# Second K part: VectorE block transposes and 512-byte DMA runs in place of TensorE transposes

## What was changed

The eight key units of the second part are no longer turned by TensorE. VectorE turns each in 32 x 32 blocks into one of two 1 MB buffers, one for each batch row (a part of `V` and the first slot of the weight ring). When the four units of a batch row are there, SyncE issues 16 transfers that carry them to `kT`; each writes 32 partitions, four heads and a run of 128 floats (512 bytes). So that these runs are whole, the units of this part take every fourth context row as their stationary operand, and not 128 neighbouring ones. The copy of value unit 24 waits for the first move, the score of head group 4 for its own. The weight loads 14 to 17 are issued earlier, the weight item for ring slot 0 and the mask after the second move, and the warm-up products at the start are 63 of 73 columns where they were 33 of 140.

```diff
-WARM = [("first", 33), ("norm4", 5), ("turn4", 3), ("soft2", 9), ("pv2", 1), ("lo", 3), ("move", 2), ("norm5", 5), ("turn5", 3), ("rank", 2)]
+WARM = [("first", 63), ("norm4", 5), ("turn4", 3), ("soft2", 9), ("pv2", 1), ("lo", 3), ("move", 2), ("norm5", 5), ("turn5", 3), ("rank", 2)]
 K_FIRST = TILES
+MOVES = 16
+MOVED = TILES
...
-        ACT_SPLIT_AFTER = {4: (13,), 18: (16,), 21: (17,)}
-        DVE_SPLIT_AFTER = {14: (14, 15), 18: (16,), 21: (17,)}
+        ACT_SPLIT_AFTER = {4: (13,), 17: (16,), 18: (17,)}
+        DVE_SPLIT_AFTER = {14: (14, 15), 18: (16,), 19: (17,)}
...
+        k_blocks = {2: vraw[:, 0:SLOT], 3: ring[:, 0, :]}
...
         def turned(n):
 
-            return key_of(n // 4 - 3) if n % 4 == 1 else None
+            k = key_of(n // 4 - 3) if n % 4 == 1 else None
+            return k if k is not None and k < MOVED else None
+
+        def moved(u):
+
+            return key_of(u) is not None and key_of(u) >= MOVED
...
+            def move_keys(m):
+
+                sp.wait_ge(s["k_turned"], 4 * m + 4 - MOVED)
+                g, b = 4 * (m // 2), m % 2
+                for i in range(4):
+                    src = k_blocks[m][S * i:S * i + S, :].rearrange("p (g j n) -> p j g n", g=4, j=4)
+                    for j in range(4):
+                        sp.dma_start(kT[S * j:S * j + S, g:g + 4, b, P * i:P * i + P], src[:, j])\
+                          .then_inc(s[f"k_in{m}"], 16)
...
             sp.dma_start(rw_t[:, :], rw_d).then_inc(s["rw_in"], 16)
+            for i in range(14, 18):
+                load_raw(i)
             for i in range(4, 9):
                 load_item(i)
-                if i == 6:
-                    load_raw(14)
-                    load_raw(15)
                 if i == 7:
...
-            load_raw(16)
-            load_raw(17)
-            for i in range(9, ITEMS - 8 + SLOTS):
+            for i in range(9, ITEMS - 9 + SLOTS):
                 load_item(i)
-            sp.wait_ge(s["kT_psum"], KUNITS)
+            for m in range(2, 4):
+                move_keys(m)
+            sp.wait_ge(s["k_in3"], 16 * MOVES)
+            load_item(ITEMS - 9 + SLOTS)
             for g in range(4):
                 sp.dma_start(nmask[S * g:S * g + S, :], mask_d).then_inc(s["mask_in"], 16)
...
-                    chi, clo = (v[:, 512 * kc + P * c:512 * kc + P * c + P] for v in hi_lo["c", b])
+                    chi, clo = (v[:, 512 * kc:512 * kc + 512] for v in hi_lo["c", b])
+                    if moved(u):
+                        chi, clo = (v.rearrange("p (m c) -> p c m", c=4)[:, c] for v in (chi, clo))
+                    else:
+                        chi, clo = (v[:, P * c:P * c + P] for v in (chi, clo))
...
-            warm("first", 7, kn[:, 0, 0:256].bitcast(BF16), 140)
+            warm("first", 7, kn[:, 0, 0:256].bitcast(BF16), 73)
...
-            pe.wait_ge(s["kT_ready"], KUNITS)
+            pe.wait_ge(s["kT_ready"], MOVED)
             pe.wait_ge(s["qTx_ready"], 8)
...
+                    if g == 4:
+                        pe.wait_ge(s[f"k_in{2 + b}"], 16 * MOVES)
                     pe.matmul(bank(SBANKS[k % 3]), qTx[:, g, b, :], kT[:, g, b, :],
                               start=True, stop=True).then_inc(s["sx_done"], 1)
...
                         ins.then_inc(s["kn_ready"], 1)
+                        if moved(u - 1):
+                            dve.wait_ge(s["kn_ready"], v + 1)
+                            if v == 12:
+                                dve.wait_ge(s["item_used"], I_XO)
+                            dve.transpose(k_blocks[v // 4].rearrange("p (m r c) -> p c m r", c=4, r=S)[:, v % 4],
+                                          kn[:, v % 3, :].rearrange("p (m r) -> p m r", r=S)).then_inc(s["k_turned"], 1)
...
                         if k >= 3:
-                            act.wait_ge(s["kT_psum"], k - 2)
+                            act.wait_ge(s["kT_psum"], min(k - 2, MOVED))
+                        if k - 3 >= MOVED:
+                            act.wait_ge(s["k_turned"], k - 2 - MOVED)
...
+                        if v == 8:
+                            act.wait_ge(s["k_in2"], 16 * MOVES)
                         act.activation(V[:, v // TILES, v % TILES, :], unit_bank(u), ACT.Copy)\
                            .then_inc(s["v_ready"], 1)
```

More of the change, by code:

```diff
@@ L88 @@
 qsq_done qms_ready rq_ready qn_ready qnT_psum qTx_ready
-kv_unit_done kraw_ready kms_ready kms_eps rk_ready kn_ready kT_psum kT_ready v_ready
+kv_unit_done kraw_ready kms_ready kms_eps rk_ready kn_ready kT_psum kT_ready k_turned k_in2 k_in3 v_ready
 sx_done pmax_ready pexp_done pn_ready ptx_psum ptx_ready ox_done otx_ready
```

## The program it belongs to

```python
# B=2, Q=32 latents, CTX=512 rows, H=32 heads, KVH=8, HD=128
k = rmsnorm((ctx @ Wk.T).reshape(B, CTX, KVH, HD))    # 1024 x 1024
v = (ctx @ Wv.T).reshape(B, CTX, KVH, HD)             # 1024 x 1024
q = rmsnorm((layernorm(x) @ Wq.T).reshape(B, Q, H, HD))
scores = q @ k.T / sqrt(HD) + mask                    # needs k with HD on partitions
out = softmax(scores) @ v @ Wo.T
x = x + out
```

## The kernel as it stood

| | |
|---|---|
| time, median of 3 | 240.83 us |
| profiled execution, its own time | 242.2 us |
| its span | 240.3 us |
| TensorE busy | 230.8 us (96%) |
| VectorE busy | 112.7 us (47%) |
| ScalarE busy | 114.6 us (48%) |
| TensorE, 128.0 to 147.3 us of the span | busy 19.30 of 19.30 us |
| VectorE, the same stretch | busy 5.51 us |
| ScalarE, the same stretch | busy 13.63 us |
| DMA, the same stretch | 1% of its time |
| VectorE block transpose, 128 x 512 f32 (L894; L1042 writes with a stride) | 711 ns; 1056 ns |
| one load of the mask (32 rows of 2 KB), from issue to landing | 1.9 us |

### Its profile

How to read it: one execution, slowest core, us unless ns; L and a number is a source line. 1 busy time by engine, 2 the same in 40 slices (tenths; PEclk the granted TensorE clock), 3 DMA queues, 4 the chain that set the end, 5 groups by cost and what they waited for, 6 DMA issues and landing times.

```text
span 240.3 us, 4424 instructions
## 1 busy us (share of the span) xinstructions
PE 230.8 (96%) x1725; PEld 156.1 (65%) x1725; DVE 112.7 (47%) x331; ACT 114.6 (48%) x320; POOL 29.5 (12%) x49
## 2 busy tenths in 40 slices
PE   5999999999999999999898999999999999999993
PEld 5878767778544465733486888875776767755551
DVE  1989816635496320624242420015562726066862
ACT  4579243745751241534389853135566566401210
POOL 1000011233202020331222330000000000000000
PEclk9999999999999999999999999999999999999999
DMA  6999948918798999989990001005999000013000
GB/s 210 363 399 421 419 179 274 382 49 344 262 338 326 426 428 419 423 271 386 420 390 8 0 4 44 0 0 174 390 422 380 40 0 0 3 38 140 5 3 22
DMA packets 12357, 52.86 MB, mean 220 GB/s; under 512 B 1264, under 2 KB 4720, under 8 KB 7344
## 3 DMA queue, kind: packets, MB, share of 16 engines
q1 hardware_dynamic: 11824, 51.72, 56.4%
q10 hardware_dynamic: 512, 0.85, 1.0%
HBM read 52.44 MB, written 0.13 MB: 219 GB/s over the span
## 4 chain that ended last, share of the span: by engine, by line
PE 82%; DMA 9%; DVE 3%; ACT 3%; issue 2%; DVEq 0%; ACTq 0%
PE ps L366 35%; DMA ring<-in_items 7%; PE ps L670 6%; PE ps L651 6%; PE ps L627 5%; PE ps L418 4%; PE ps L518 4%; PE ps L606 3%; PE ps L568 3%; PE ps L661 3%; PE ps L375 3%; PE ps L395 2%; DMA kT<-in_kv 2%; PE ps L640 2%; PE ps L727 1%
## 5 line engine op out<-in xcount | busy, mean ns | idle before, releaser
L366 PE MATMUL ps<-wsp,cts 128*128 128x512 f32 x372 | 93.2, 400 | 0.0
L366 PEld LDWEIGHTS ps<-wsp,cts 128*128 128x128 f32 x372 | 67.8, 188 | 16.4 <-issue 2.1
L1013 DVE CUSTOM_DVE_ANT_0 r<-ps,kn 128x512 f32<-128x512 f32 x16 | 11.1, 691 | 29.2 <-PE ps L651 29.2
L770 DVE TENSOR_SCALAR kn<-kn,sc 128x128 f32<-128x128 f32 x64 | 13.9, 281 | 13.7 <-POOL sc L1331 13.7
L1280 ACT ACTIVATE r<-r,sc 128x512 f32<-128x512 f32 x16 | 11.6, 724 | 16.1 <-DVE sc L1013 16.1
L1132 ACT ACTIVATE ksq<-kn 128x128 f32<-128x128 f32 x64 | 19.0, 298 | 0.5
L1137 ACT ACTIVATE V<-ps 128x512 f32<-128x512 f32 x16 | 9.3, 594 | 16.6 <-PE ps L366 16.6
L670 PE MATMUL ps<-r,V 128*128 128x128 f32 x128 | 17.0, 277 | 0.1
L1331 POOL TENSOR_TENSOR sc<-sc 128x4 f32<-128x4 f32 x16 | 16.6, 1038 | 1.3
L651 PE MATMUL ps<-kT,r 128*128 128x512 f32 x32 | 16.5, 603 | 0.0
L670 PEld LDWEIGHTS ps<-r,V 128*128 128x128 f32 x128 | 15.5, 192 | 0.5 <-ACT r L1289 0.5
(11 more groups left out here) (227 smaller groups left out, 297.3 us busy)
## 6 DMA issues: line engine op xcount, KB each, us to landing
ring<-in_items SPq DMA_DIRECT2D x32, 1024.0 KB, 9.0
lastw<-in_l1w SPq DMA_DIRECT2D x5, 1024.0 KB, 11.9
kT<-in_kv SPq DMA_DIRECT2D x9, 256.0 KB, 7.1
V<-in_ctx SPq DMA_DIRECT2D x2, 1024.0 KB, 9.9
kT<-in_kv SPq DMA_DIRECT2D x4, 512.0 KB, 10.5
lastw<-in_items SPq DMA_DIRECT2D x2, 1024.0 KB, 7.5
r<-in_fb SPq DMA_DIRECT2D x1, 1408.0 KB, 5.8
V<-in_kv SPq DMA_DIRECT2D x2, 512.0 KB, 9.8
```

The costliest lines, as they stand in the source:

```text
L366: mm = pe.matmul(unit_bank(u), a, w, start=(kc == 0 and q == 0), stop=(kc == KC - 1 and q == 2))
L770: ins = dve.tensor_scalar(cols, cols, rk[v % 2][:, g:g + 1], None, ALU.mult)
```

## A guess before measuring

TensorE was taken to set the time where the change acts: 3.5 us of turnings and a 0.74 us wait go, 4.2 us, less an estimated 1 us stall, leaving 3.2 us. Predicted 237.7 us, range 235.8 to 240.9.

## On the chip

The kernel now needs 1.1% more time.

The kernel with the change takes 243.59 us (median; 242.96 to 244.29) against 240.96 us of the kernel before beside it: ratio 1.0107, 95% interval 1.0064 to 1.0150. It is slower, where 237.7 us had been forecast.

A forecast was written before the change was run, and what follows sets the result against it.

The forecast's parts named there:

- The gain: Second K part on TensorE: eight turnings, 3.5 us, and one wait for a copy, 0.74 us, go: 4.2 us.
- The time at which the keys are ready: VectorE's block transpose of the fourth key unit ends near 132.5 us, before SyncE issues the first move.
- The price of an issue: SyncE issues the first move's 16 transfers at about 0.43 us each, 7 us; the last lands near 141.5.
- the stall of 1 us: TensorE waits about 1 us for value unit 24's bank, wanted at about 141.3 us, after a 0.6 us copy.
- the strongest way to the other side: SyncE's 512-byte transfers issue at 0.7 us each: stall 5 us, mask late, 242 us; slower overall had chance 0.15.
- The clock: TensorE's granted clock behind the stall: the forecast has no term for a fall.
- The mask behind the moves: The mask, queued behind the moves, comes late if transfers issue at 0.7 us; part of the 242 us case.
- Strided weight loads: In the moved units, would also cost time if no longer hidden behind the products; no separate size or chance.
- The earlier loads and the regrouped warm-up: Regrouped warm-up products and earlier weight loads: counted as nothing, within 0.3 us.

The follow-up runs named there:

- the rest of the change alone: Kernel before, plus only the 63 warm-up products of 73 columns, earlier weight loads 14 to 17 and their earlier splits; TensorE still turns keys: 241.90 us, ratio 1.0012.

## Review

### Why the prediction was wrong

The main cause of the loss: the first batch row of keys is carried by 16 transfers that SyncE issues at 0.65 us each, one after the other. The last landed at 144.6 us; TensorE wanted the bank of value unit 24, whose copy waits for this landing, at 142.4. It stood idle for 2.93 us and then worked at a granted clock of 0.54 for 3.6 us. Together the wait and the low clock cost the block 4.7 us, more than the 4.0 us that the change takes out of it. With half as many transfers (half of these keys are then left uncarried) the stall and the low clock were gone, and the kernel took 239.71 us where the change beside it took 244.27.

By the length of the block of key and value products ahead of the scores:

| kernel | block | what it shows |
|---|---|---|
| before | 36.77 us | |
| change, first move into a buffer that no value unit needs, mask ahead of the second | 32.77 us | gain of the change itself: 4.0 |
| change, TensorE given useless products in the stall | 35.88 us | the late move: 3.1 |
| change | 37.47 us | the low clock: 1.6 |

So 36.77 - 4.0 + 3.1 + 1.6 = 37.47 us: the block lost 0.70 us. The late move alone would have left it 0.9 us shorter than before; the low clock behind it turned that into a loss. The forecast had the block 3.2 us shorter. Of the 3.9 us between, 2.1 are the wait (3.1 where 1 had been put), 1.6 the clock (put at nothing) and 0.2 the gain.

- **The gain was right in the block.** The forecast took 4.2 us away (eight turnings of about 0.45 us and one wait of 0.74 us); 4.0 us were measured in the block. With nobody waiting for the moves the whole kernel took 238.62 us, 0.9883 of the kernel before: 2.8 us less, so that 1.2 us of the 4.0 did not show in the time.
- **The time at which the keys are ready was right.** The block transpose of the fourth unit was put at 132.5 us and ended at 132.8; the landing of one transfer was put at 2 us and took 2.0.
- **The price of an issue was wrong; this is the step that failed.** 16 issues were put at 0.43 us each, 7 us, from loads of the mask and of another small tensor out of memory. They took 10.42 us. Half the runs in each left it at 10.34 us; half the transfers made it 5.24 us and the stall vanished (239.71 us, 0.9873 of the kernel before; both of these kernels leave half of the moved keys uncarried). It is a price per transfer, larger for these copies within the core's memory than for the loads I took it from. What makes it 0.65 and not 0.43 was not tried. So the stall of 1 us became 2.93 us. It would have been about 4 us if TensorE had wanted the bank at 141.3 us, as forecast; it came at 142.4, in part because the block began 0.6 us later than in the trace before, and that hid some of the miss by luck. The forecast named this as the strongest way to the other side, at 0.7 us an issue, a stall of 5 us and 242 us, and gave slower only 15 in 100.
- **The clock was not in the sum; this is the second step that failed.** After 2.93 us without work TensorE ran at a granted clock of 0.54, mostly at 1.2 GHz and not at 2.4, for 3.6 us, and the 60 products behind took 15.49 us and not 13.90. With 13 useless products in the stall the clock stayed at 1.00, and the kernel took 240.97 us, 0.9986 of the kernel before: the late move ate the gain, and the clock made the loss. The Trainium skill, "TensorE: Matmul & The Clock Gate", section "What's actually happening", says that the throttled state is the default and activity releases it; the trace agrees, with 0.54 behind the stall, 0.98 after 3.6 us of products, and 1.00 throughout with the stall filled.
- **The mask behind the moves cost nothing that reached the end.** The other way to a loss that the forecast named made the first scores 0.21 us late; from the first score product to the start of the last products 76.96 us passed before and after.
- **Strided weight loads were rightly left at nothing much.** One took 310 ns in the moved units where a packed one takes 188 (median), and it hides behind the products: with no wait in the way, the block with these loads was 4.0 us shorter than before.
- **The earlier loads and the regrouped warm-up show no cost, but "within 0.3 us" is not shown.** Alone they measured 1.0012 of the kernel before (0.9975 to 1.0049), which leaves room for 1.2 us.

The Trainium skill, "DMA: Bandwidth & Descriptors", section "Issuing engines are not separate DMA queues", says that the time on the issuing sequencer is usually small relative to the transfer itself. For one of these transfers it is a third, 0.65 us of issue against 2.0 us to its landing. For 16 of them it is nearly all: the issues follow one another, 10.42 us, and only the last landing adds its 2.0 us, with the DMA engines at most 44% busy. For many small transfers on one queue the measurement decides.

One part stays open. The block explains 0.70 us of a loss of 2.6 us (1.5 to 3.6). The kernels that hold the moves, whatever their block, measured about 0.4 to 1.9 us above what their block says. The spans of the two profiled executions differ by 1.6 us: 0.6 us ahead of the block, 0.7 in it and 0.3 behind the last products. Some lies outside the span: time less span was 2.47 us (median) for the change and 1.85 us for the kernel before, but 1.81 us with the stall filled. Ahead of the block nothing was settled. In three of the seven traces with the regrouped warm-up (the rest of the change alone, half the transfers, the change repeated) the 12 products that follow the warm-up took 4.6 to 5.0 us, and 2.85 us in the trace before, at a granted clock given as 1.00 in both. In two of these three the block began at 124.8 and 124.2 us, against 122.6 before; with the rest of the change alone it began at 122.6 all the same. Whether the warm-up is behind the open part was not tried further.

### What to carry to other kernels

Before work is moved to the DMA, count its transfers and multiply by the issue time of one of the same kind, on the queue that issues them; bytes and bandwidth say little when sixteen of 64 KB cost 10 us. Then set the landing of the last against the first wait that needs it, and price a miss on a saturated TensorE at more than its idle time, since the clock can fall behind it (here 1.6 us on top of 2.93). The same moves with a buffer nobody needed early, and with the mask ahead of the second, made the kernel 1.2% faster than before (0.5 to 1.8).

### What the hardware showed that I had not expected

A copy within the core's memory held SyncE's queue for 0.65 us whether it carried 128 runs of 512 bytes or 64, where a load of 64 KB of mask held it for 0.43 to 0.50. A stall of almost the same length did not always bring the clock down: after 2.59 us the 60 products took 13.89 us in one execution, after 2.78 and 2.93 us 15.51 and 15.49 in two others. A weight load that takes every fourth 4-byte element took 310 ns and not 188.
